# A fused feed-forward, attention, feed-forward kernel on 8 cores: another call order on all engines, other PSUM regions, another engine split, 10 blank products

### Which function is being tuned?

```python
def ffn(x, W_r, W_k, W_v, mu_r, mu_k):           # x: 32 x 512 x 256
    x_prev = x shifted by one row, zeros first
    xr, xk = mu_r*x + (1-mu_r)*x_prev, mu_k*x + (1-mu_k)*x_prev
    k_act = square(relu(xk @ W_k.T))
    return sigmoid(xr @ W_r.T) * (k_act @ W_v.T)

def attention(x, Wq, Wk, Wv, Wo, bo):            # 16 heads of 16
    q, k, v = heads of x @ Wq, x @ Wk, x @ Wv
    p = softmax(einsum('nahd,nbhd->nab', q, k) / 4, axis=2)   # 16 x 16 for a sequence
    return einsum('nab,nbsd->nasd', p, v) as rows @ Wo + bo

x = x + 0.5 * ffn(layernorm(x), ...)
x = x + attention(layernorm(x), ...)
x = x + 0.5 * ffn(layernorm(x), ...)
```

### What does the change do?

The four lists of calls are put in another order, other engines take some calls, and the table of PSUM regions is drawn anew. No operation is added or dropped but for two blank products (8 become 10) behind the first transposes. VectorE now issues the first `mix_prev` ahead of the statistics of the second batch's second half; ScalarE takes both weight roundings `fr` and `fv` ahead of the second batch's normalisation, and `relu(0)` ahead of the second half of `mix_high(0, "r")`. `r_high(0)` now writes the region that `k(0)` held and so waits for `relu(0)`. `v(7)` follows `v(6)` in `ps_a` and waits for its gating.

```diff
-NORM_BY = ["act", "dve", "act", "act", "act", "act", "act", "dve", "act", "dve", "act", "dve", "act", "act"]
+NORM_BY = ["act", "dve", "act", "act", "act", "act", "act", "dve", "dve", "act", "dve", "act", "act", "act"]
...
-MIX_LOW_BY = {"k": ["dve", "dve", "pool", "pool", "pool", "pool", "pool", "dve"], "r": ["pool", "dve", "pool", "pool", "pool", "dve", "dve", "pool"]}
-ACT_LOW_BY = ["dve", "pool", "dve", "pool", "pool", "pool", "dve", "dve"]
+MIX_LOW_BY = {"k": ["dve", "dve", "pool", "pool", "pool", "pool", "pool", "dve"], "r": ["pool", "dve", "pool", "dve", "pool", "dve", "dve", "pool"]}
+ACT_LOW_BY = ["dve", "pool", "dve", "dve", "dve", "pool", "dve", "pool"]
...
-            ("turn_f", 0): (ps_b, None), ("k", 0): (ps_c, None), ("turn_f", 1): (ps_b, mixed["r"].at(0)),
-            ("r", 0): (ps_a, None), ("v", 0): (ps_c, relu_made.at(0)), ("k", 1): (ps_a, gate_made.at(0)),
-            ("turn_f", 2): (ps_b, mixed["r"].at(1)), ("r", 1): (ps_c, gated.at(0)),
+            ("turn_f", 0): (ps_b, None), ("k", 0): (ps_a, None), ("turn_f", 1): (ps_c, None),
+            ("r", 0): (ps_a, relu_made.at(0)), ("v", 0): (ps_b, mixed["r"].at(0)), ("k", 1): (ps_a, gate_made.at(0)),
+            ("turn_f", 2): (ps_b, gated.at(0)), ("r", 1): (ps_c, mixed["r"].at(1)),
...
-            ("r", 7): (ps_c, relu_made.at(7)), ("v", 6): (ps_a, mixed["r"].at(7)), ("v", 7): (ps_b, gate_made.at(6)),
+            ("v", 6): (ps_a, mixed["r"].at(7)), ("r", 7): (ps_c, relu_made.at(7)), ("v", 7): (ps_a, gated.at(6)),
...
         # TensorE
-            turn_f(0, 0); turn_f(0, 1); warm(8); k_high(0, 0); k_high(0, 1); k_low(0); turn_f(1, 0); turn_f(1, 1)
+            turn_f(0, 0); turn_f(0, 1); warm(10); k_high(0, 0); k_high(0, 1); k_low(0); turn_f(1, 0); turn_f(1, 1)
...
-            k_high(7, 0); k_high(7, 1); k_low(7); r_high(6, 0); r_high(6, 1); r_low(6); r_high(7, 0); r_high(7, 1)
-            v_high(6, 0); v_low(6, 0); v_high(6, 1); v_low(6, 1); r_low(7); v_high(7, 0); v_low(7, 0); v_high(7, 1)
+            k_high(7, 0); k_high(7, 1); r_high(6, 0); r_high(6, 1); k_low(7); r_low(6); v_high(6, 0); r_high(7, 0)
+            v_high(6, 1); v_low(6, 0); v_low(6, 1); r_high(7, 1); r_low(7); v_high(7, 0); v_low(7, 0); v_high(7, 1)
...
         # ScalarE
-            mix_high(0, "k", 1); scale(0, "r", 0); scale(0, "r", 1); split_high("fr"); normalize_f(1, 0)
-            mix_high(0, "r", 0); mix_high(0, "r", 1); relu(0); split_high("fv"); square_high(0); scale(1, "k", 0)
-            scale(1, "k", 1); square(0); mix_high(1, "k", 0); mix_high(1, "k", 1); make_gate(0); scale(1, "r", 0)
+            mix_high(0, "k", 1); scale(0, "r", 0); scale(0, "r", 1); split_high("fr"); split_high("fv")
+            normalize_f(1, 0); mix_high(0, "r", 0); relu(0); mix_high(0, "r", 1); scale(1, "k", 0); scale(1, "k", 1)
+            square_high(0); square(0); mix_high(1, "k", 0); mix_high(1, "k", 1); make_gate(0); scale(1, "r", 0)
...
         # VectorE
-            stats("1", 1, 0); stats("1", 1, 1); mix_prev(0, "k", 0); mix_prev(0, "k", 1); moments("1", 1)
+            stats("1", 1, 0); mix_prev(0, "k", 0); mix_prev(0, "k", 1); stats("1", 1, 1); moments("1", 1)
...
         # GpSimd
-            root("1", 2); add_ffn(pool, 0, 0); add_ffn(pool, 0, 1); root("a", 0); set_heads(); act_low(pool, 1)
-            split_low(pool, "k"); mix_low(pool, 2, "k"); root("1", 3); mix_low(pool, 2, "r"); root("a", 1)
+            root("1", 2); add_ffn(pool, 0, 0); add_ffn(pool, 0, 1); root("a", 0); act_low(pool, 1)
+            split_low(pool, "k"); mix_low(pool, 2, "k"); set_heads(); root("1", 3); add_ffn(pool, 1, 0)
+            mix_low(pool, 2, "r"); root("a", 1); split_low(pool, "o"); mix_low(pool, 3, "k"); add_ffn(pool, 2, 0)
```

More of the change, by code:

```diff
@@ L31 @@
 FFNS = [("1", 0), ("1", 1), ("1", 2), ("1", 3), ("2", 0), ("2", 1), ("2", 2), ("2", 3)]
-NORM_BY = ["act", "dve", "act", "act", "act", "act", "act", "dve", "act", "dve", "act", "dve", "act", "act"]
-NORM_A_BY = ["dve", "act", "dve", "act", "dve", "dve", "act", "act"]
-MIX_HIGH_BY = {"k": ["act", "act", "act", "act", "dve", "act", "act", "act", "dve", "dve", "act", "act", "dve", "act", "act", "act"],
-               "r": ["act", "act", "act", "act", "dve", "act", "act", "dve", "act", "act", "act", "act", "dve", "dve", "dve", "dve"]}
-MIX_LOW_BY = {"k": ["dve", "dve", "pool", "pool", "pool", "pool", "pool", "dve"], "r": ["pool", "dve", "pool", "pool", "pool", "dve", "dve", "pool"]}
-ACT_LOW_BY = ["dve", "pool", "dve", "pool", "pool", "pool", "dve", "dve"]
-ADD_BY = ["pool", "pool", "dve", "dve", "dve", "dve", "pool", "pool", "pool", "pool", "pool", "dve", "pool", "pool", "pool", "pool", "pool", "dve"]
-BIAS_BY = ["dve", "pool", "pool", "pool"]
+NORM_BY = ["act", "dve", "act", "act", "act", "act", "act", "dve", "dve", "act", "dve", "act", "act", "act"]
+NORM_A_BY = ["dve", "act", "act", "act", "dve", "dve", "act", "act"]
+MIX_HIGH_BY = {"k": ["act", "act", "act", "act", "dve", "dve", "dve", "act", "act", "act", "act", "act", "act", "act", "act", "dve"],
+               "r": ["act", "act", "act", "act", "act", "act", "dve", "act", "act", "act", "act", "act", "dve", "act", "dve", "act"]}
+MIX_LOW_BY = {"k": ["dve", "dve", "pool", "pool", "pool", "pool", "pool", "dve"], "r": ["pool", "dve", "pool", "dve", "pool", "dve", "dve", "pool"]}
+ACT_LOW_BY = ["dve", "pool", "dve", "dve", "dve", "pool", "dve", "pool"]
+ADD_BY = ["pool", "pool", "pool", "dve", "pool", "dve", "dve", "pool", "pool", "pool", "pool", "dve", "dve", "pool", "pool", "pool", "dve", "dve"]
+BIAS_BY = ["dve", "pool", "dve", "pool"]
 HEADS_HIGH_BY = ["act", "act", "dve", "dve"]
@@ L208, in macaron @@
         PSUM = {
-            ("turn_f", 0): (ps_b, None), ("k", 0): (ps_c, None), ("turn_f", 1): (ps_b, mixed["r"].at(0)),
-            ("r", 0): (ps_a, None), ("v", 0): (ps_c, relu_made.at(0)), ("k", 1): (ps_a, gate_made.at(0)),
-            ("turn_f", 2): (ps_b, mixed["r"].at(1)), ("r", 1): (ps_c, gated.at(0)),
+            ("turn_f", 0): (ps_b, None), ("k", 0): (ps_a, None), ("turn_f", 1): (ps_c, None),
+            ("r", 0): (ps_a, relu_made.at(0)), ("v", 0): (ps_b, mixed["r"].at(0)), ("k", 1): (ps_a, gate_made.at(0)),
+            ("turn_f", 2): (ps_b, gated.at(0)), ("r", 1): (ps_c, mixed["r"].at(1)),
             ("v", 1): (ps_a, relu_made.at(1)), ("turn_a", 0): (ps_b, mixed["r"].at(2)),
[L213 to L216, removed]
+            ("k", 2): (ps_c, gate_made.at(1)), ("r", 2): (ps_a, gated.at(1)), ("turn_f", 3): (ps_b, zt_l_made.at(0)),
+            ("heads", 0): (ps_c, relu_made.at(2)), ("v", 2): (ps_b, mixed["r"].at(3)),
+            ("o", 0): (ps_c, heads_t_made.at(0)), ("r", 3): (ps_a, gate_made.at(2)), ("k", 3): (ps_b, gated.at(2)),
+            ("turn_a", 1): (ps_c, x2_made.at(0)), ("turn_f", 4): (ps_b, relu_made.at(3)),
             ("heads", 1): (ps_c, zt_l_made.at(1)), ("v", 3): (ps_a, gate_made.at(3)),
@@ L532, in _ @@
             gram(0); v_high(1, 1); v_low(1, 0); turn_corner(0); v_low(1, 1); turn_a(0); gram_wk(0); k_high(2, 0)
-            scores(0); k_high(2, 1); k_low(2); sum_scores(0); turn_f(3, 0); turn_f(3, 1); r_high(2, 0)
+            scores(0); k_high(2, 1); k_low(2); sum_scores(0); r_high(2, 0); turn_f(3, 0); turn_f(3, 1)
             spread_attention(0); r_high(2, 1); mix_v(0); r_low(2); heads_first(0); heads_last(0); gram(1)
-            v_high(2, 0); v_low(2, 0); turn_corner(1); o_high(0, 0); o_high(0, 1); o_low(0, 0); o_low(0, 1)
@@ L536, in _ @@
[L536 to L540, removed]
@@ L546, in _ @@
-            v_low(5, 0); v_high(5, 1); v_low(5, 1); turn_f(7, 0); turn_f(7, 1); k_high(6, 0); k_high(6, 1); k_low(6)
-            k_high(7, 0); k_high(7, 1); k_low(7); r_high(6, 0); r_high(6, 1); r_low(6); r_high(7, 0); r_high(7, 1)
-            v_high(6, 0); v_low(6, 0); v_high(6, 1); v_low(6, 1); r_low(7); v_high(7, 0); v_low(7, 0); v_high(7, 1)
+            v_high(2, 0); v_low(2, 0); o_high(0, 0); turn_corner(1); o_high(0, 1); o_low(0, 0); o_low(0, 1)
+            gram_wk(1); v_high(2, 1); v_low(2, 1); scores(1); r_high(3, 0); k_high(3, 0); sum_scores(1)
@@ new lines, in _ @@
+            k_high(3, 1); k_low(3); spread_attention(1); turn_a(1); mix_v(1); turn_f(4, 0); turn_f(4, 1)
+            r_high(3, 1); r_low(3); gram(2); heads_first(1); turn_corner(2); heads_last(1); v_high(3, 0)
+            v_low(3, 0); gram_wk(2); v_high(3, 1); v_low(3, 1); scores(2); o_high(1, 0); o_low(1, 0); sum_scores(2)
+            turn_a(2); o_high(1, 1); spread_attention(2); k_high(4, 0); mix_v(2); k_high(4, 1); o_low(1, 1)
+            k_low(4); gram(3); heads_first(2); turn_corner(3); heads_last(2); turn_f(5, 0); gram_wk(3); turn_f(5, 1)
@@ new lines, in _ @@
+            turn_a(3); scores(3); o_high(2, 0); o_low(2, 0); sum_scores(3); o_high(2, 1); o_low(2, 1); r_high(4, 0)
+            spread_attention(3); r_high(4, 1); mix_v(3); r_low(4); k_high(5, 0); heads_first(3); heads_last(3)
```

(77 more changed lines are left out.)

18 lines of the change are left out of this document (removed).

### Where does the old version spend its time?

One profiled execution on the slowest core, in us unless ns is written; L12 is line 12 of the kernel. 1 busy time (PEld: TensorE's weight loads), 2 busy tenths in 40 slices (PEclk: granted clock), 3 DMA queues, 4 the chain that ended last, 5 costly groups with the idle time before them and its releaser, 6 DMA issues.

```text
span 148.6 us, 3691 instructions; the slowest of 8 cores (145.5 to 148.6 us)
## 1 busy us (share of the span) xinstructions
PE 139.7 (94%) x1022; PEld 131.6 (89%) x1022; DVE 122.3 (82%) x288; ACT 97.0 (65%) x165; POOL 81.5 (55%) x89
## 2 busy tenths in 40 slices
PE   6954998999999999999999999999999999999991
PEld 6943898899989999998999998999999999889990
DVE  0556988989997999779998979599697999999943
ACT  2144989999778997108696356549860969589620
POOL 1051792639895420981319957550499379905293
PEclk9999599999999999999999999999999999999999
DMA  2699930000000000000000000000000000231025
GB/s 77 143 220 297 277 125 2 0 0 4 2 0 0 7 0 0 0 4 2 0 0 7 0 0 4 0 0 0 4 2 2 0 4 2 82 130 47 28 83 199
DMA packets 5986, 6.52 MB, mean 44 GB/s; under 512 B 592, under 2 KB 5072, under 8 KB 5968
## 3 DMA queue, kind: packets, MB, share of 16 engines
q1 hardware_dynamic: 5408, 5.97, 13.5%
q10 hardware_dynamic: 560, 0.33, 0.7%
HBM read 4.20 MB, written 2.10 MB: 42 GB/s over the span
## 4 chain that ended last, share of the span: by engine, by line
PE 84%; DMA 7%; ACT 3%; DVE 2%; issue 2%; SPq 1%; DVEq 0%; ACTq 0%
PE ps_a L351 12%; PE ps_d L365 10%; PE ps_c L351 9%; PE ps_c L359 8%; PE ps_d L435 7%; DMA res<-in_x 7%; PE ps_a L359 6%; PE ps_c L501 5%; PE ps_b L336 5%; PE ps_c L336 5%; PE ps_b L328 4%; PE ps_b L342 2%; PE ps_c L342 2%; PE ps_a L328 2%; PE ps_b L351 1%
## 5 line engine op out<-in xcount | busy, mean ns | idle before, releaser
L259 POOL TENSOR_TENSOR act_l<-act_k,act_h 128x512 fp32r<-128x512 f32 x8 | 10.2, 1297 | 15.4 <-ACT act_k L623 15.4
L293 POOL TENSOR_TENSOR res<-res,gate 128x512 f32<-128x512 f32 (+1 forms) x12 | 14.5, 1221 | 7.5 <-DVE gate L792 7.4
L567 ACT ACTIVATE z_f<-res,shift,rstd 128x256 f32<-128x256 f32 x21 | 11.2, 599 | 5.8 <-POOL shift L930 5.8
L721 DVE BATCH_NORM_STATS2 stats<-res 128x6 f32<-128x256 f32 x28 | 10.1, 413 | 2.3 <-DMA res<-in_x 1.8
L435 PE MATMUL ps_d<-z_a 128*128 128x256 f32 (+1 forms) x64 | 11.2, 328 | 0.0
L435 PEld LDWEIGHTS ps_d<-z_a 128*128 128x128 f32 x64 | 10.0, 191 | 1.0 <-issue 0.2
L250 POOL TENSOR_TENSOR mix1k_l<-mix1k,mix1k_h 128x512 fp32r<-128x512 f32 x4 | 5.5, 1378 | 8.1 <-ACT mix1k_h L605 8.1
L328 PE MATMUL ps_b<-constants,z_f 128*128 128x128 f32 x56 | 8.4, 278 | 1.5 <-DVE z_f L747 1.5
L524 PE MATMUL ps_d<-blank 128*128 128x128 f32 x58 | 8.4, 313 | 1.4 <-POOL blank L932 1.4
L524 PEld LDWEIGHTS ps_d<-blank 128*128 128x128 f32 x58 | 8.2, 228 | 1.4 <-issue 1.4
L926 POOL TENSOR_TENSOR rstd<-var,minus_half 128x4 f32<-128x4 f32 x8 | 9.2, 1144 | 0.2
(11 more groups left out here) (222 smaller groups left out, 519.1 us busy)
## 6 DMA issues: line engine op xcount, KB each, us to landing
res<-in_x SPq DMA_DIRECT2D x7, 256.0 KB, 7.5
out<-res SPq DMA_DIRECT2D x6, 256.0 KB, 2.2
out<-res SPq DMA_DIRECT2D x4, 128.0 KB, 1.7
res<-in_x ACTq DMA_DIRECT2D x1, 256.0 KB, 4.1
w_fk<-in_f_wk SPq DMA_DIRECT2D x1, 256.0 KB, 4.6
w_fr<-in_f_wr SPq DMA_DIRECT2D x1, 256.0 KB, 6.9
w_fv<-in_f_wv SPq DMA_DIRECT2D x1, 256.0 KB, 7.1
w_k<-in_wk SPq DMA_DIRECT2D x1, 256.0 KB, 7.2
```

Of the source, the lines that this page charges most:

```text
L259: done = eng.tensor_tensor(act_l[s][:, part, :], act_k[s][:, part, :], act_h[s][:, part, :].bitcast(F32), ALU.subtract)
L293: eng.tensor_tensor(stream, stream, gate[q % 2][:, part, :], ALU.add).then_inc(added[ADD_BY[2 * q + h]].sem, 1)
L567: act.activation(z[:, t, :], res[b][:, t, :], ACT.Identity, scale=rstd[n, b][:, t:t + 1], bias=shift[n, b][:, t:t + 1]).then_inc(made.sem, 1)
```

### How fast was the old version?

| | |
|---|---|
| time, median of 3 runs | 149.99 us (149.65 to 150.09) |
| the profiled execution's own time | 150.21 us |
| its span, slowest core (core 4) | 148.6 us |
| spans of the 8 cores | 145.5 to 148.6 us |
| PE busy | 139.7 us, 94% of the span |
| PE weight loads | 131.6 us, 89% |
| DVE busy | 122.3 us, 82% |
| ACT busy | 97.0 us, 65% |
| POOL busy | 81.5 us, 55% |
| PE's share of the chain that ended last | 84% |
| PE's waits on core 4, all but the first 1.4 us for the blank tile | 2.2 us for `mix0k_h`, 1.5 us for `z_f`, 0.5 us for `act_l` |

### What did the forecast say?

The prediction took TensorE's work as the bound from about 29 us, so only the start could move. Core 4 near 146.8 us, the others 146.2 to 147, plus 1.6 us of device time above the longest span, made 148.4 us (147.2 to 150.2).

### Did it help?

Change in run time: +1.8%.

The changed kernel took 152.44 us, median of 4 runs, against 149.82 us; the ratio is 1.0185, 95% interval 1.0136 to 1.0234. It became slower.

A forecast was written before the change was run, and what follows sets the result against it.

The forecast's parts named there:

- Core 4 is slower by a late input and a low clock, and the new order ends that: At the start on core 4: mix ahead of statistics wins back 1.8 us of clock and about 1.3 us of wait.
- the 1.8 us it counted back: First eight products on core 4: 3.64 us at 1.2 GHz, later 1.84 us; the gain expected if the clock stays up.
- Part is given back: 0.6 to 1.2 us for the rounding of the value weight and the relu: Start, every core: rounding (0.62 us) ahead of second batch's normalisation, first gate product waiting for relu (1.02 us), cost 0.6 to 1.2 us.
- The clock stays up: First products on core 4: TensorE's 2.2 us gap falls to a few tenths, so the clock stays up, 1.8 us back.
- TensorE's work sets the length of the rest and stays: From about 29 us to the last product: TensorE is busy without notable gaps, and the change leaves its work unchanged.
- the other side: Middle and end: two or three TensorE waits of half a microsecond, one clock fall (1.8 us), near 151.3 us; slower 0.14.

### Why was the prediction wrong, point by point?

**The measured cause.** The change made the kernel slower, 1.0185 times, because two calls were moved so that an instruction of GpSimd and one of VectorE, both on tiles in SBUF, held each other up. (1) VectorE's statistics of the second batch's second half, taken behind the first mix, release GpSimd's power over 128x4 elements for the second batch's normalisation 0.08 us behind the start of VectorE's 1.22 us subtraction instead of 0.12 us ahead of it. The power then takes 2.04 us instead of 1.04 us. With the statistics alone put back the ratio fell to 1.0059 and the quickest of the 8 cores from 148.3 to 147.1 us; in the kernel before, the late statistics alone made 1.0115. Cutting the subtraction in four, with no call moved, shortened the power to 1.25 us and the quickest core to 147.5 us, 0.8 of the 1.2 us, so the collision and not the order as such makes most of it. (2) GpSimd's 0.35 us copy, moved away from in front of its 2.59 us subtraction, let that subtraction start amid VectorE's two attention-normalisation tiles, which took 1.73 us instead of 0.77 us. With the copy alone put back the ratio was 1.0091 and the quickest core took 147.4 us. With both put back it took 146.1 us and the ratio was 1.0036, no longer clear of 1. So the two hold 2.2 of the 2.7 us that the quickest core lost (145.6 to 148.3 us); 0.5 us remain: the rest of the new start wins 0.3 us up to the first gram product, and the reordered middle and end lose 0.8 us.

The Trainium skill says the same of the first: on the page "SBUF — State Buffer", section "SBUF: two separate sides", GpSimd shares a port pair with VectorE operations that have two SBUF inputs or a 2-port mode, and the loser blocks until the instruction in flight is done. The cut into quarters agrees (2.04 to 1.25 us). That the first to start holds the pair for its whole instruction does not fit one case, by the profile's times: in the kernel before, the power started first, ran 1.04 us, and the subtraction begun 0.12 us behind it took its usual 1.22 us.

**"Core 4 is slower by a late input and a low clock, and the new order ends that": right in mechanism, wrong in worth.** The mix ahead of the statistics did bring the first product 3.7 to 3.8 us behind the first transpose on every core of the profiled run; before it was 3.6 to 5.6 us, the longest on core 4. But the prediction took one profile's slowest core for the rule. Over 24 further runs of the kernel before, 0.7 cores of 8 showed a low clock per run, and the slowest core was one of them in 6; on another chip it was in 11 of 17. So the 1.8 us it counted back were there to win in a quarter of the runs on the one and in two thirds on the other. And the sum was short by its own terms: it put the other cores at 146.2 to 147 us, but two of them had spans of 146.9 us at full clock. With the 0.6 to 1.2 us given back, and at most 0.2 and 0.7 us to win at their first product, the later of the two ends at 147.3 to 147.9 us, which makes a time of 148.9 to 149.5 us and not 148.4 us.

**"Part is given back: 0.6 to 1.2 us for the rounding of the value weight and the relu": this step failed.** It looked at the calls put ahead of the second batch's normalisation on ScalarE and left out the input that this normalisation waits for. The rounding was free: ScalarE idled another 1.20 us behind it for GpSimd's shift. What was not counted is the path statistics, moments, power, shift, z_f, whose first link was the very call that the change moved behind the mix. The power was 0.27 us late at its start (14.03 to 14.30 us on core 0) and 1.27 us late at its end. With the statistics late in the kernel before and nothing else changed, the quickest core lost 1.9 us. And what the step did price was worth nothing: with the statistics and the copy put back, but the rounding and the relu still early, the attention's first gram product (its normalised rows multiplied with themselves) came 18.8 us behind the kernel's first product of `k_high(0)`, where it was 19.1 us before.

**"The clock stays up": wrong.** It stayed up at the first product and fell behind the next waits, 0.5 us for the subtraction and 0.8, 0.2 and 0.2 us after it: on the slowest core the sixteen first gate products took 3.65 us, where the same products in the kernel before took 2.1 us. 3.7 cores per run had a low mean clock, 0.7 before. A core that it hits loses 1.5 us (the first gram product 25.4 us behind the first transpose, 23.9 us at full clock). Yet it is not the main cause of the loss: the quickest cores lost 2.7 us at full clock, and with blank products in those waits only 1.2 cores were low and the time was still 152.8 us. In that profiled run the two slowest cores had got their first input late and fell to 1.2 GHz ahead of those waits. What share of the 2.6 us in time is the clock's stays open.

**"TensorE's work sets the length of the rest and stays": nearly.** With the whole start put back, the reordered middle still cost 0.7 us on the quickest core. Most of it, 0.6 us, lies between the second and the third gram product (20.5 us, before 19.9 us), and the trace shows no wait of TensorE there. No run isolates the call that makes it. The prediction named the other side (waits in the middle, 151.3 us), but gave slower only 0.14 and looked for such waits in the middle and the end. The waits that opened on TensorE (0.5, 1.0 and 0.4 us) all lie between the first product and the end of the first gram product.

### What carries over to other kernels?

When a call is moved behind another, follow what it releases on the other engines, down to the smallest operation: here 0.75 us of statistics moved the start of a power over 128x4 elements by 0.27 us, across the start of a 1.22 us VectorE instruction, and that made 1.2 to 1.9 us. Look at every pair of VectorE and GpSimd instructions on SBUF that start within a few tenths of a microsecond of each other; a short copy that seems to waste GpSimd's time can be what keeps two of them apart. Cutting the long VectorE instruction gave back part of the loss without moving a call. And read a gain from the slowest core only after looking at how often it is the slowest for that reason.
